# The first four x tiles of each feed-forward pass of a hybrid block quantised as one round of 1024 columns

## The chip, the cores and the metric

The kernel runs on one core of one Trainium2 chip. The metric is the device time of one execution in microseconds (us). Engines are named as in the profile: PE is TensorE's matmul, PEld its weight load, DVE VectorE, ACT ScalarE, POOL GpSimd, SP the engine that issues the DMAs.

## What is computed

Four sequences of 1024 tokens with 256 channels go through four residual steps:

```
x = x + attention(layernorm(x))     # 16 heads of 16, window of 64 keys
x = x + ffn(layernorm(x))
x = x + mixer(layernorm(x))         # time mixing with a decaying scan over each sequence
x = x + ffn(layernorm(x))           # the same weights as before

def fp4_quant_dequant(x):           # blocks of 16 along the last dim
    scale = maximum(max(abs(xb)) / 6, 1e-12)
    xn = xb / scale
    q = GRID[searchsorted(MID, abs(xn))] * sign(xn) * scale

def ffn(x):                         # 256 -> 2 x 704 -> 256; x, h and all weights quantised so
    h = silu(fp4_linear(x, w_gate)) * fp4_linear(x, w_up)
    return fp4_linear(h, w_down)
```

## The kernel before, in words

The 4096 tokens are 32 tiles of 128 rows that stay in SBUF (xres). Each engine has its own list of instructions, written out by hand in loops, and runs it in that order; semaphores are the only link between engines. Attention runs in turns s = 0 to 42 on every engine, each turn working on several tiles at different stages; the mixer runs in steps of 512 tokens, 8 chunks deep in a pipeline.

A feed-forward pass is a loop of steps too (ffn_pool L375, ffn_act L663, ffn_pe L944, ffn_dve L1313, each with a step function). A round g quantises, in one go, the 704 columns of h of tile g and the 256 columns of x of tile g + 4 (AHEAD = 4). The rounds -4 to -1 have no h yet: each handles the 256 columns of one x tile, 0 to 3. One round goes through: maxima of the blocks (DVE, maxima L1335), scale (POOL), its inverse (DVE, L1345), divide (POOL, L403), magnitude into PSUM banks 0 and 1 (ACT, L677), away and back, two instructions that round (DVE, L1353, L1362), scale_back (POOL, L412), turn, the transposes of 128 columns each into PSUM banks 2 and 3 (PE, L947), high and low, which split the result into two parts (ACT L687, DVE L1370). Then PE runs gate_up (L969) in three column parts A, B and C of 512, 512 and 384 columns, silu (ACT, L701) and product (DVE, L1383) give h, and down (L998) the output. Ahead of a round its x tile is normalised: stats and mean (DVE, L1316, L1329), rstd and shift (POOL, L378, L389), normalise (ACT, L666). Buffers go by g % 2. high(g) waits for the gate and up matmuls of tile g + 2, whose x parts lay in the buffers that it writes; silu of tile n waits for part B, part A of tile n + 1 for silu of tile n.

The stages overlap by lists: feed-forward step k of the first pass stands at the end of attention turn 36 + k for k = 0 to 6, on all engines (L556, L826, L1210, L1565). The last steps of the first pass hold the first mixer steps (mixer_at), and the last mixer steps hold the first steps of the second pass (ffn_at, L653, L934, L1282, L1665): DVE at mixer steps 8, 9, 11, 12, 12, POOL at 10, 10, 10, 11, 12, 12, ACT at 11, 11, 11, 12, 12, 13, PE at 13 five times.

Of attention these matter here. DVE's values_in (L1473) copies the values of tile s - 6 at the start of turn s; POOL's share_values (L485) of turn s passes on those of tile s - 5, so in POOL's turn 36 it waits for DVE's turn 37. POOL's first rstd of the first pass waits for all these copies (A["vcopy"]) as well. ACT's last exponential of a turn is exps(s - 8, 3), and the next turn begins with exps(s - 9, 0) (L781), on which PE's turn_probs(s - 8, 0) (L1133) of the turn before waits; it stands behind project_values(s - 5) (L1084) and ahead of the scores of the next tile in PE's order. The first magnitude of the first pass waits until the last scores have left PSUM (A["sub"]).

Of the kernel before, what the change touches and what calls it, by code (L numbers as in the profile page):

```python
# [21 lines left out]
P = 128  # L22
# [12 lines left out]
def hybrid_kernel(nc, x, a_wq, a_wk, a_wv, a_wo, k_init, v_init, time_decay, mix_k, mix_v, mix_r,  # L35
# [28 lines left out]
    with ExitStack() as ctx:  # L64
# [9 lines left out]

        xres = sb("xres", [P, NT * D])
# [85 lines left out]
        f_small = sb("f_small", [P, 2, 16], F32, sf)  # L161
        f_in = [sb(f"f_in{i}", [P, I + D], F32, sf) for i in range(2)]
        f_y = [sb(f"f_y{i}", [P, I + D], F32, sf) for i in range(2)]
        f_q = [sb(f"f_q{i}", [P, I + D], F32, sf) for i in range(2)]
        f_s = [sb(f"f_s{i}", [P, HB + XB], F32, sf) for i in range(2)]
        f_inv = sb("f_inv", [P, HB + XB], F32, sf)
        f_sg = sb("f_sg", [P, I], F32, sf)

        f_hi = [sb(f"f_hi{i}", [P, IC + DC, P], F32R, sf) for i in range(2)]
        f_lo = [sb(f"f_lo{i}", [P, IC + DC - 1, P], F32R, sf) for i in range(2)]  # L170
# [63 lines left out]
        AHEAD = 4  # L234
        LAST = IC + DC - 1
        m_banks = psum[:, 0:I + D]
# [4 lines left out]
        def joint(layer, g):  # L241

            return layer * (NT + AHEAD) + g + AHEAD + 1

        def cols_of(g):
            return slice(0 if g >= 0 else I, I + D if g + AHEAD < NT else I)

        def blocks_of(g):
            return slice(0 if g >= 0 else HB, HB + XB if g + AHEAD < NT else HB)

# [123 lines left out]

        def ffn_pool(pool, layer):  # L375
            base = layer * NT

            def rstd(n):  # L378
# [6 lines left out]
                pool.tensor_scalar(f_small[:, n % 2, 8:9], f_small[:, n % 2, 7:8], LN_EPS, None, ALU.add).then_inc(F["var"], 1)  # L385
                pool.wait_ge(F["var"], base + n + 1)
                pool.tensor_tensor(f_small[:, n % 2, 9:10], f_small[:, n % 2, 8:9], minus_half[:, :], ALU.pow).then_inc(F["rstd"], 1)

            def shift(n):  # L389
                if not 0 <= n < NT:  # L390
                    return
                pool.wait_ge(F["rstd"], base + n + 1)
                pool.tensor_scalar(f_small[:, n % 2, 10:11], f_small[:, n % 2, 6:7], f_small[:, n % 2, 9:10], -1.0,  # L393
                                   ALU.mult, ALU.mult).then_inc(F["shift"], 1)

            def scale(g):
                if not -AHEAD <= g < NT:
                    return
                b = blocks_of(g)
                pool.wait_ge(F["max"], joint(layer, g))  # L400
                pool.tensor_scalar(f_s[g % 2][:, b], f_s[g % 2][:, b], 1.0 / FP4_MAX, FP4_FLOOR, ALU.mult, ALU.max).then_inc(F["scale"], 1)

            def divide(g):  # L403
                if not -AHEAD <= g < NT:
# [4 lines left out]
                pool.tensor_tensor(blocks(f_y[g % 2][:, c]), blocks(f_in[g % 2][:, c]),  # L409
                                   per_block(f_inv[:, b], b.stop - b.start), ALU.mult).then_inc(F["y"], 1)  # L410

            def scale_back(g):  # L412
                if not -AHEAD <= g < NT:
# [3 lines left out]
                pool.tensor_tensor(blocks(f_q[g % 2][:, c]), blocks(f_q[g % 2][:, c]),  # L417
                                   per_block(f_s[g % 2][:, b], b.stop - b.start), ALU.mult).then_inc(F["z"], 1)
# [10 lines left out]
        def _(pool):  # L429
# [113 lines left out]

            ffn = ffn_pool(pool, 0)
            for s in range(NT + 11):
# [10 lines left out]
                if s in (36, 37, 38, 39, 40, 41, 42):  # L556
                    ffn(s - 36)
# [73 lines left out]

            def mix_step(s):
# [12 lines left out]

            mixer_at = (35, 36, 37, 40)
            for s in range(7, NT + 11):
# [5 lines left out]
            ffn_at = (10, 10, 10, 11, 12, 12)  # L653
# [5 lines left out]
            for s in range(len(ffn_at), NT + 11):  # L659
# [3 lines left out]
        def ffn_act(act, layer):  # L663
            base = layer * NT

            def normalise(n):  # L666
# [6 lines left out]
                wait(act, F["y"], joint(layer, g - 2))  # L673
# [1024 lines left out]
```

## Time and profile before

| | |
|---|---|
| median of three runs | 985.14 us (981.9 to 985.29) |
| profiled execution | 984.82 us |
| its span, first to last instruction | 983.0 us |
| mean granted TensorE clock | 0.964 of full |

How to read the rows below: a line of busy time by stage gives for each engine its busy us and its number of instructions in a stretch, and PEclk, the granted clock of TensorE as a share of full speed (0.50 is 1.2 GHz, 1.00 is 2.4 GHz). A line of a timeline gives the start in us from the span's start, the duration in us, the engine, the line of the code, the operation, what is written and read with its shape (partitions x elements), and in square brackets the idle time of that engine just before, with what ended it ("issue" is a wait for nothing that the profile shows). L258 to L260 are a helper that issues three matmuls, for gate, up, down and the projections alike; L1311 is a helper for all low parts.

### The profile page before, as it was taken

How to read it: one execution, taken by the hardware profiler on the slowest of the kernel's cores; microseconds unless marked ns; L12 is line 12 of the kernel's file. 1: busy time of each engine (PE TensorE's matmuls, PEld its weight loads, DVE VectorE, ACT ScalarE, POOL GpSimd, SP SyncE). 2: the span in 40 equal slices, each digit the busy share in tenths (PEclk: the TensorE clock that was granted, in tenths of full speed). 3: DMA queues.
4: the chain of work that ended last, by engine and by line, in shares of the span. 5: the costliest groups of instructions: out<-in, count | busy, mean ns of one | idle time of the engine just before them, and what ended most of it. 6: DMA issues, size and time to landing. Idle time of an engine off the chain costs nothing.

```text
span 983.0 us, 21543 instructions
## 1 busy us (share of the span) xinstructions
PE 897.8 (91%) x7942; PEld 735.2 (75%) x7942; DVE 823.9 (84%) x1402; ACT 540.8 (55%) x900; POOL 556.6 (57%) x755
## 2 busy tenths in 40 slices
PE   3799999999999777999999968999967799999998
PEld 2678888878888666989889865445536698988887
DVE  5578787877777749999999867999994999999986
ACT  2477777766766644444444447677833445444432
POOL 4435654522120247777777543578777777777753
PEclk8799999999999989999999998999987999999999
DMA  9100000000000000000000000000000000000001
GB/s 292 59 2 2 2 2 3 2 2 2 2 3 2 2 1 1 1 1 1 1 1 1 1 1 1 0 1 0 1 0 1 6 17 22 18 21 22 17 23 33
DMA packets 14630, 14.16 MB, mean 14 GB/s; under 512 B 2498, under 2 KB 14272, under 8 KB 14528
## 3 DMA queue, kind: packets, MB, share of 16 engines
q1 hardware_dynamic: 14528, 12.79, 4.2%
q8 instruction: 65, 1.06, 0.5%
q14 instruction: 37, 0.30, 0.1%
HBM read 8.59 MB, written 4.19 MB: 13 GB/s over the span
## 4 chain that ended last, share of the span: by engine, by line
PE 74%; DVE 9%; POOL 6%; issue 5%; ACT 4%; DMA 1%; DVEq 0%; SPq 0%; ACTq 0%; POOLq 0%
PE psum L258 16%; PE psum L260 14%; PE psum L259 14%; PE psum L1167 6%; PE psum L1244 6%; PE psum L966 5%; PE psum L1149 4%; PE psum L1128 3%; PE psum L1112 2%; POOL f_y L409 1%; POOL f_q L417 1%; DVE a_VB L1481 1%; ACT m_old L857 1%; PE psum L1179 1%; PE psum L1026 1%
## 5 line engine op out<-in xcount | busy, mean ns | idle before, releaser
L258 PE MATMUL psum<-guT_hi,f_hi 128*128 128x512 f32 (+1 forms) x384 | 156.3, 407 | 16.4 <-DVE f_lo L1311 13.5
L409 POOL TENSOR_TENSOR f_y<-f_in,f_inv 128x960 f32<-128x960 f32 (+2 forms) x72 | 118.5, 1645 | 57.7 <-DVE f_inv L1351 57.7
L260 PE MATMUL psum<-guT_hi,f_lo 128*128 128x512 f32 (+1 forms) x384 | 145.7, 379 | 0.0
L259 PE MATMUL psum<-guT_lo,f_hi 128*128 128x512 f32 (+1 forms) x384 | 145.6, 379 | 0.0
L417 POOL TENSOR_TENSOR f_q<-f_q,f_s 128x960 f32<-128x960 f32 (+2 forms) x72 | 118.5, 1646 | 5.0 <-DVE f_q L1367 5.0
L696 ACT ACTIVATE f_hi<-psum 128x1024 fp32r<-128x1024 f32 x56 | 57.5, 1026 | 89.0 <-PE psum L966 89.0
L674 ACT ACTIVATE f_in<-xres,f_small 128x256 f32<-128x256 f32 x64 | 38.5, 601 | 121.3 <-POOL f_small L393 121.3
L258 PEld LDWEIGHTS psum<-guT_hi,f_hi 128*128 128x128 f32 x384 | 73.0, 190 | 38.1 <-DVE f_lo L1311 21.0
L1487 DVE TENSOR_REDUCE a_max<-psum 128x4 f32<-128x512 f32 x128 | 84.6, 683 | 17.9 <-PE psum L1128 17.9
L786 ACT ACTIVATE a_E<-a_E 128x512 f32<-128x512 f32 x128 | 76.9, 627 | 37.0 <-DVE a_E L1496 36.5
L258 PE MATMUL psum<-dnT_hi,f_hi 128*128 128x256 f32 x320 | 92.1, 288 | 3.8 <-DVE xres L1395 3.8
L794 ACT ACTIVATE a_PT<-psum 128x512 f32<-128x512 f32 x128 | 72.5, 592 | 41.0 <-PE psum L1149 40.9
L467 POOL TENSOR_SCALAR a_small<-a_small 128x1 f32<-128x1 f32 x32 | 7.1, 221 | 152.1 <-DVE a_small L1464 151.9
L259 PE MATMUL psum<-dnT_lo,f_hi 128*128 128x256 f32 x320 | 91.3, 285 | 0.0
L260 PE MATMUL psum<-dnT_hi,f_lo 128*128 128x256 f32 x320 | 90.9, 284 | 0.0
L1311 DVE TENSOR_TENSOR f_lo<-psum,f_hi 128x896 fp32r<-128x896 f32 (+2 forms) x72 | 70.9, 984 | 19.3 <-ACT f_hi L699 11.1
L1496 DVE TENSOR_TENSOR a_E<-psum,a_max 128x512 f32<-128x512 f32 x128 | 84.5, 661 | 0.0
L1342 DVE TENSOR_REDUCE f_s<-f_in 128x60 f32<-128x960 f32 (+2 forms) x72 | 74.8, 1039 | 8.7 <-POOL f_q L417 8.4
L260 PEld LDWEIGHTS psum<-guT_hi,f_lo 128*128 128x128 f32 x384 | 72.7, 189 | 11.9
L1149 PE MATMUL psum<-ident,a_E 128*128 128x128 f32 x512 | 74.2, 278 | 6.4 <-ACT a_E L786 6.4
L259 PEld LDWEIGHTS psum<-guT_lo,f_hi 128*128 128x128 f32 x384 | 73.0, 190 | 8.9
L966 PE MATMUL psum<-ident,f_q 128*128 128x128 f32 x512 | 69.7, 277 | 7.5 <-DVE f_hi L1311 4.9
(212 smaller groups left out, 2617.6 us busy)
## 6 DMA issues: line engine op xcount, KB each, us to landing
xres<-in_L_attn_a_x_dram SPq DMA_DIRECT2D x8, 512.0 KB, 6.1
out_dram<-xres SPq DMA_DIRECT2D x32, 128.0 KB, 1.7
dn_nat<-in_L_ffn_w_down_dram SPq DMA_DIRECT2D x1, 704.0 KB, 9.7
gu_nat<-in_L_ffn_w_gate_dram SPq DMA_DIRECT2D x1, 640.0 KB, 7.1
gu_nat<-in_L_ffn_w_up_dram SPq DMA_DIRECT2D x1, 640.0 KB, 8.1
aq_nat<-in_L_attn_a_Wq_dram SPq DMA_DIRECT2D x1, 256.0 KB, 3.8
ak_nat<-in_L_attn_a_Wk_dram SPq DMA_DIRECT2D x1, 256.0 KB, 4.4
av_nat<-in_L_attn_a_Wv_dram SPq DMA_DIRECT2D x1, 256.0 KB, 4.7
```

The costliest lines, as they stand in the source:

```text
L258: pe.matmul(dst, lhs[0], rhs[0], start=first, stop=False)
L259: pe.matmul(dst, lhs[0], rhs[1], start=False, stop=False)
L260: return pe.matmul(dst, lhs[1], rhs[0], start=False, stop=last)
L409: pool.tensor_tensor(blocks(f_y[g % 2][:, c]), blocks(f_in[g % 2][:, c]), per_block(f_inv[:, b], b.stop - b.start), ALU.mult).then_inc(F[" ...
L417: pool.tensor_tensor(blocks(f_q[g % 2][:, c]), blocks(f_q[g % 2][:, c]), per_block(f_s[g % 2][:, b], b.stop - b.start), ALU.mult).then_inc ...
L786: act.activation(part, part, ACT.Exp).then_inc(A["exp"], 1)
L794: act.activation(a_PT[:, j * HQ:(j + 1) * HQ, :], bank[PT_BANK[j]][:, :].rearrange("p (h t) -> p h t", h=HQ), ACT.Copy).then_inc(A["pev"], 1)
L966: m = pe.transpose(t_banks[:, c, :], f_q[g % 2][:, o:o + P], ident[:, :])
L1149: m = pe.transpose(bank[PT_BANK[j]][:, i * P:(i + 1) * P], a_E[n % 2][:, j * HQ + i, :], ident[:, :])
L1342: dve.tensor_reduce(f_s[g % 2][:, b], blocks(f_in[g % 2][:, c]), AX_X, ALU.max, apply_absolute_value=True).then_inc(F["max"], 1)
L1487: dve.tensor_reduce(a_max[n % 2][:, j * HQ:(j + 1) * HQ], bank[j][:, :].rearrange("p (h k) -> p h k", h=HQ), AX_X, ALU.max).then_inc(A["ma ...
L1496: dve.tensor_tensor(a_E[n % 2][:, j * HQ:(j + 1) * HQ, :], bank[j][:, :].rearrange("p (h k) -> p h k", h=HQ), a_max[n % 2][:, j * HQ:(j + ...
```

## The change

The rounds -4 to -1 become one round, still called -4, with the columns of the x tiles 0 to 3 side by side: 1024 columns, 64 blocks, eight transposes. is_round names the rounds that there are. To let four tiles be normalised ahead of it, f_small has four slots instead of two, and the pass has three more steps: stats, mean, rstd, shift and normalise of the tiles 0 to 3 stay in the steps n to n + 2, everything else, those of the later tiles too, moves three steps on. The two buffers of f_in, f_y, f_q, f_s, f_hi and f_lo become one tile each of twice the width; the wide round lies in its first 1024 columns (or eight blocks of 128), where round 0 lies too, so high(0) now waits for the gate and up matmuls of tile 3, where it waited for those of tile 2. The lists of places have three more entries each, and the mixer's places in the first pass are three steps later, which are the same steps.

```diff
+        def is_round(g):
+            return g == -AHEAD or 0 <= g < NT
+        def width(g):
+            return AHEAD * D if g < 0 else I + D if g + AHEAD < NT else I
         def joint(layer, g):
-            return layer * (NT + AHEAD) + g + AHEAD + 1
+            return layer * (NT + 1) + (g + 2 if g >= 0 else 1 if g >= -AHEAD else 0)
...
+        def early_or_late(operation, n):
+            if n < AHEAD:
+                operation(n)
+            if n - 3 >= AHEAD:
+                operation(n - 3)
...
             def step(s):
-                scale_back(s - 9)
-                rstd(s - 2)
-                shift(s - 2)
-                scale(s - 7)
-                divide(s - 7)
+                scale_back(s - 12)
+                early_or_late(rstd, s - 2)
+                early_or_late(shift, s - 2)
+                scale(s - 10)
+                divide(s - 10)
...
+            ffn_at = (36, 36, 36, 36, 36, 36, 38, 39, 40, 41, 42)      # POOL, first pass
-                if s in (36, 37, 38, 39, 40, 41, 42):
-                    ffn(s - 36)
+                for k, at in enumerate(ffn_at):
+                    if s == at:
+                        ffn(k)
-            ffn_at = (10, 10, 10, 11, 12, 12)                          # POOL, second pass
+            ffn_at = (8, 8, 8, 8, 8, 9, 11, 12, 12)
...
             def high(g):
-                if not -AHEAD <= g < NT:
+                if not is_round(g):
                     return
                 act.wait_ge(F["T"], joint(layer, g))
-                wait(act, F["dn"], base + g - 1)
-                wait(act, F["guC"], base + min(g - 1 + AHEAD, NT))
+                wait(act, F["dn"], base + max(g - 1, 0))
+                wait(act, F["guC"], base + (min(max(g - 1, 0) + AHEAD, NT) if g >= 0 else 0))
                 if g < 0:
-                    act.activation(f_hi[g % 2][:, IC - 1:LAST, :], t_banks[:, IC - 1:LAST, :], ACT.Copy).then_inc(F["hi"], 1)
+                    act.activation(f_hi2[:, 0:AHEAD * DC, :], t_banks, ACT.Copy).then_inc(F["hi"], 1)
...
             def step(s):
-                normalise(s - 2)
-                high(s - 9)
-                silu(s - 6)
-                magnitude(s - 7)
+                early_or_late(normalise, s - 2)
+                high(s - 12)
+                silu(s - 9)
+                magnitude(s - 10)
...
+            ffn_at = (35, 35, 36, 36, 37, 37, 39, 40, 40, 41)          # ACT, first pass
-            ffn_at = (11, 11, 11, 12, 12, 13)                          # ACT, second pass
+            ffn_at = (9, 9, 9, 10, 10, 10, 12, 13, 13)
...
             def step(s):
-                turn(s - 8)
-                gate_up(s - 5, "B")
-                gate_up(s - 5, "C")
-                gate_up(s - 4, "A")
-                down(s - 9)
+                turn(s - 11)
+                gate_up(s - 8, "B")
+                gate_up(s - 8, "C")
+                gate_up(s - 7, "A")
+                down(s - 12)
...
+            ffn_at = (40, 40, 40, 40, 40, 40, 40, 40, 41, 42)          # PE, first pass
-            ffn_at = (13, 13, 13, 13, 13)                              # PE, second pass
+            ffn_at = (13, 13, 13, 13, 13, 13, 13, 13)
...
             def step(s):
-                low_last(s - 9)
-                product(s - 6)
-                mean(s - 1)
-                maxima(s - 6)
-                away(s - 7)
-                inverse(s - 6)
-                residual(s - 10)
-                back(s - 7)
-                stats(s)
-                low(s - 8)
+                low_last(s - 12)
+                product(s - 9)
+                early_or_late(mean, s - 1)
+                maxima(s - 9)
+                away(s - 10)
+                inverse(s - 9)
+                residual(s - 13)
+                back(s - 10)
+                early_or_late(stats, s)
+                low(s - 11)
...
+            ffn_at = (33, 33, 34, 34, 35, 38, 39, 40, 41, 42)          # DVE, first pass
-            ffn_at = (8, 9, 11, 12, 12)                                # DVE, second pass
+            ffn_at = (6, 6, 7, 7, 8, 11, 12, 13)
```

The entry k of such a list (from 0) is the turn or mixer step at whose end step k stands. In the diff the words behind # that name an engine are added here.

## Rows read from the trace of the kernel before

**Rows 1.** The profile's first part: busy us, share of the span, instructions.

```profile
PE 897.8 (91%) x7942; PEld 735.2 (75%) x7942; DVE 823.9 (84%) x1402; ACT 540.8 (55%) x900; POOL 556.6 (57%) x755
```

**Rows 2.** Busy time by stage: stretch, its us, engines, PEclk, DMA share, GB/s.

```profile
300.00:350.00 50.00, 42.49 (x672) 35.01 (x668) 33.56 (x78) 28.94 (x57) 8.20 (x21) 0.93 0.01 2
...
400.00:450.00 50.00, 50.00 (x317) 44.90 (x316) 48.68 (x72) 23.33 (x29) 37.24 (x46) 1.00 0.00 1
...
650.00:700.00 50.00, 46.85 (x146) 25.53 (x145) 49.53 (x50) 37.92 (x70) 38.28 (x39) 0.97 0.00 1
```

**Rows 3.** Timeline of ACT around attention's turns 36, 37 and 39.

```profile
309.02 0.63 ACT L786 ACTIVATE a_E<-a_E 128x512 f32<-128x512 f32 x1 [0.22 <-DVE a_E L1496]
311.26 0.63 ACT L786 ACTIVATE a_E<-a_E 128x512 f32<-128x512 f32 x1 [1.61 <-DVE a_E L1496]
...
338.72 0.39 ACT L685 ACTIVATE psum<-f_y 128x256 f32<-128x256 f32 x1 [1.81 <-DVE a_E L1496]
339.05 0.61 ACT L786 ACTIVATE a_E<-a_E 128x512 f32<-128x512 f32 x1
```

**Rows 4.** Timeline of POOL, 313 to 323 us.

```profile
313.50 0.40 POOL L492 COPY a_VA<-a_VB 64x256 f32<-64x256 f32 x1 [8.68 <-DVE a_VB L1481]
313.95 0.40 POOL L494 COPY a_VA<-a_VB 64x256 f32<-64x256 f32 x1
321.59 0.21 POOL L385 TENSOR_SCALAR f_small<-f_small 128x1 f32<-128x1 f32 x1 [7.24 <-DVE f_small L1333]
...
322.56 0.27 POOL L393 TENSOR_SCALAR f_small<-f_small 128x1 f32<-128x1 f32 x1
```

**Rows 5.** Timeline of DVE: its copy of the values at the start of turns 34 and 37.

```profile
284.33 0.42 DVE L1481 COPY a_VB<-psum 128x256 f32<-128x256 f32 x1 [0.86 <-PE psum L260]
...
313.01 0.42 DVE L1481 COPY a_VB<-psum 128x256 f32<-128x256 f32 x1 [0.52 <-PE psum L260]
```

**Rows 6.** Timeline of PE, end of turn 36.

```profile
312.81 0.60 PE L1149 MATMUL psum<-ident,a_E 128*128 128x128 f32 x4
```

**Rows 7.** Busy time in stretches of two us at the mixer's end, columns as above.

```profile
732.00:734.00 2.00, 0.00 (x0) 0.00 (x0) 0.57 (x3) 0.37 (x1) 1.36 (x4) 0.50 0.00 0
...
744.00:746.00 2.00, 2.00 (x7) 1.60 (x6) 1.38 (x5) 0.90 (x2) 1.88 (x4) 0.64 0.00 0
```

**Rows 8.** Timeline of PE, the restart at the mixer's end.

```profile
739.61 6.56 PE L1258 MATMUL psum<-boT,m_w 128*128 128x256 f32 x16 [10.17 <-issue]
```

**Rows 9.** Timeline of all engines: narrow and wide forms in the first pass's start.

```profile
350.40 0.25 DVE L1351 RECIPROCAL f_inv<-f_s 128x16 f32<-128x16 f32 x1 [1.10 <-POOL f_s L401]
...
351.18 0.41 DVE L1311 TENSOR_TENSOR f_lo<-psum,f_hi 128x256 fp32r<-128x256 f32 x1
...
373.23 1.09 PE L966 MATMUL psum<-ident,f_q 128*128 128x128 f32 x8 [0.36 <-POOL f_q L417]
...
374.93 1.01 ACT L696 ACTIVATE f_hi<-psum 128x1024 fp32r<-128x1024 f32 x1
...
377.21 1.07 DVE L1311 TENSOR_TENSOR f_lo<-psum,f_hi 128x896 fp32r<-128x896 f32 x1
```

**Rows 10.** Timeline of PE and DVE: marks of the first pass's start.

```profile
351.73 0.77 PE L258 MATMUL psum<-guT_hi,f_hi 128*128 128x512 f32 x1 [2.45 <-DVE f_lo L1311]
...
360.80 0.89 DVE L1389 TENSOR_TENSOR f_in<-f_sg,psum 128x704 f32<-128x704 f32 x1 [1.42 <-ACT f_sg L706]
...
366.82 1.15 DVE L1342 TENSOR_REDUCE f_s<-f_in 128x60 f32<-128x960 f32 x1 [0.52 <-POOL f_q L417]
...
376.45 0.34 PE L260 MATMUL psum<-guT_hi,f_lo 128*128 128x384 f32 x1
```

**Rows 11.** Timeline of DVE in the mixer, steps 7, 8 and 9.

```profile
654.63 2.01 DVE L1606 TENSOR_TENSOR_SCAN m_den<-td,m_den,m_ek 128x512 f32<-128x512 f32 x1 [0.47 <-ACT m_ek L874]
...
686.64 0.36 DVE L1327 BATCH_NORM_STATS2 f_small<-xres 128x6 f32<-128x256 f32 x1
...
702.79 0.12 DVE L1333 BATCH_NORM_AGGREGATE f_small<-f_small 128x2 f32<-128x6 f32 x1
```

More of the change, by code:

```diff
@@ L630, in residual, with once @@
                 pool.tensor_tensor(x, x, m_o[:, 2 * h:2 * h + 2, :].rearrange("p i d -> p (i d)"), ALU.add).then_inc(MH["res"][h], 1)
+            done = set()
+            def once(operation, *which):
+                if (operation, which) not in done:
+                    done.add((operation, which))
+                    operation(*which)
             def mix_step(s):
@@ L643, in mix_step @@
                 weigh_value(s - 4, 0)
-            mixer_at = (35, 36, 37, 40)
-            for s in range(7, NT + 11):
+            mixer_at = (38, 39, 40, 43)
+            for s in range(11, NT + 14):
                 ffn(s)
@@ L658, in _ @@
                         ffn(k)
-            for s in range(len(ffn_at), NT + 11):
+            for s in range(len(ffn_at), NT + 14):
                 ffn(s)
@@ L902, in copy_out, with once @@
                                ACT.Copy).then_inc(MH["oc"][h], 1)
+            done = set()
+            def once(operation, *which):
+                if (operation, which) not in done:
+                    done.add((operation, which))
+                    operation(*which)
             def mix_step(s):
@@ L924, in mix_step @@
                 old(s - 3, 2, 0)
-            mixer_at = (38, 38, 38, 38, 40)
-            for s in range(7, NT + 11):
+            mixer_at = (41, 41, 41, 41, 43)
+            for s in range(10, NT + 14):
                 ffn(s)
@@ L939, in _ @@
                         ffn(k)
-            for s in range(len(ffn_at), NT + 11):
+            for s in range(len(ffn_at), NT + 14):
                 ffn(s)
@@ L958, in turn @@
                 wait(pe, F["lo"], joint(layer, g - 1))
-                wait(pe, F["lo2"], base + g)
-                moves = []
+                wait(pe, F["lo2"], base + max(g, 0))
+                moves = [(c * P, c) for c in range(AHEAD * DC)] if g < 0 else []
                 if g >= 0:
                     moves += [(c * P, c) for c in range(IC - 1)] + [(I - P, LAST)]
-                if g + AHEAD < NT:
+                if 0 <= g and g + AHEAD < NT:
                     moves += [(I + c * P, IC - 1 + c) for c in range(DC)]
                 for o, c in moves:
-                    m = pe.transpose(t_banks[:, c, :], f_q[g % 2][:, o:o + P], ident[:, :])
+                    m = pe.transpose(t_banks[:, c, :], f_q[:, cols_of(g).start + o:cols_of(g).start + o + P], ident[:, :])
                 m.then_inc(F["T"], 1)
@@ L1260, in project_out, with once @@
                 m.then_inc(MH["o"][h], 1)
+            done = set()
+            def once(operation, *which):
+                if (operation, which) not in done:
+                    done.add((operation, which))
+                    operation(*which)
             def mix_step(s):
@@ L1272, in mix_step @@
                 project(s - 4, 1, 0)
-            mixer_at = (38, 38, 38, 38, 40)
-            for s in range(7, NT + 11):
+            mixer_at = (41, 41, 41, 41, 43)
+            for s in range(10, NT + 14):
                 ffn(s)
@@ L1287, in _ @@
                         ffn(k)
-            for s in range(len(ffn_at), NT + 11):
+            for s in range(len(ffn_at), NT + 14):
                 ffn(s)
@@ L1639, in inverse, with once @@
                 dve.reciprocal(m_rec[:, c, :], m_dd[:, c, :]).then_inc(MC["rec"][c], 1)
+            done = set()
+            def once(operation, *which):
+                if (operation, which) not in done:
+                    done.add((operation, which))
+                    operation(*which)
             def mix_step(s):
@@ L1655, in mix_step @@
                 inverse(s - 4, 1)
-            mixer_at = (33, 35, 36, 40)
-            for s in range(7, NT + 11):
+            mixer_at = (36, 38, 39, 43)
+            for s in range(10, NT + 14):
                 ffn(s)
@@ L1670, in _ @@
                         ffn(k)
-            for s in range(len(ffn_at), NT + 11):
+            for s in range(len(ffn_at), NT + 14):
                 ffn(s)
```

118 lines of the change are left out of this document (66 added, 52 removed).

## The prediction

> **What bounds the kernel now.** The first thing to read is the busy time of the engines [rows 1]: TensorE 91% of the span, VectorE 84%. That is an average over stages, so the next view is busy time by stage [rows 2]. Between 400 and 450 us, in the steady part of the first feed-forward pass, TensorE is busy all 50 us at full clock: nothing done on another engine moves that stretch. Between 650 and 700 us, in the mixer, VectorE has 49.53 of 50 us: there any VectorE instruction added is paid for. Between 300 and 350 us, where attention runs out and the pass warms up, no engine is full (TensorE 42.49, VectorE 33.56) and the clock is 0.93 of full: this stretch hangs on who waits for whom. The change touches the two warm-ups only, so the questions are when the first tile's gate and up matmuls begin, and what the moved instructions do to the stage they are laid into. For that I read the timelines of the engines one by one, with the code's order of the queues beside them.
>
> **The change part by part.** Everything is summed against the profiled execution, 984.82 us (span 983.0), which is 0.32 under the median of the three runs shown, 985.14.
>
> *ScalarE's normalisations move from turns 38 to 41 of attention to turns 36 and 37.* This is the largest term. A turn's feed-forward part stands at its end, so the first two normalisations now follow the last exponential of turn 36, which starts at 309.02 and lasts 0.63; in the kernel before, the next thing there is the first exponential of turn 37, at 311.26 [rows 3]. A normalisation waits for its shift from POOL. POOL does all four rstd and shift at the end of its own turn 36, and in that turn it first shares the values of tile 31: the two copies at 313.50 and 313.95, the latter done at 314.35 [rows 4], which wait for VectorE's copy at 313.01 [rows 5], the first work of VectorE's turn 37. POOL's three small operations for one tile run from 321.59 to 322.83, 1.24 us, in the kernel before [rows 4]. So the first shift is there at 314.35 + 0.05 + 1.24 = 315.65, the second 1.3 later at 316.95, the second normalisation ends 0.6 after that, at 317.55, and only then can ScalarE run the exponential that stood at 311.26. TensorE needs it for the transposes at 312.81 [rows 6]: they start at 317.55 + 0.63 + 0.05 = 318.23, 5.4 later. Behind them, in TensorE's order, stand the scores of the next tile, and everything of attention after that; nothing can overtake, and the values of tile 31, which POOL's copies need, come ahead of the wait, so it ends by itself. Bounds: 4.9 (copies and shifts a little quicker, VectorE's earlier turns unmoved) to 5.9. I take **+5.4**.
>
> *TensorE's clock after that wait.* The wait makes an idle stretch of over 5 us where TensorE had none of over 1 us. In the idle stretch that began near 729.5 us and lasted 10.17 us [rows 8], the granted clock was 0.50 (the 1.2 GHz level) from 732 us on, and after the restart at 739.61 it was still 0.64 in the mean of 744 to 746 [rows 7]: some 5 us of work at half clock. Such 5 us hold 2.5 us of work at full clock. Lower bound 0 (the clock holds, or the other engines are slower than TensorE anyway), upper 2.9. The work behind the wait is dense in TensorE, so I stay near the top: **+2.0**.
>
> *VectorE's statistics move from turns 36 to 39 to turns 33 to 35.* One tile's statistics and mean cost 0.36 and 0.12 [rows 11]. Two tiles' worth at the end of turn 34 is about 1.0 with the small waits between, and VectorE then idles 0.86 ahead of its next copy [rows 5]: 0.15 shows. Turns 33 and 35 have less and hide it. **+0.15** (0 to 0.5). What leaves turns 36 and 37 leaves idle time there.
>
> *Round -4 becomes 1024 wide, at its old place in the end of attention.* The magnitude of 0.39 at 338.72 becomes about 1.03, like ScalarE's 1024-wide copy of 1.01 [rows 9], and the exponential at 339.05 [rows 3], on which the last attention tile hangs, starts 0.65 later. Then, in a row ahead of the first gate matmul at 351.73 [rows 10]: eight transposes (1.09) for two, +0.8; a high part of 1.01 for one of 256 columns (near that magnitude's 0.39), +0.6; a low part at 1.20 (1.07 for 896 columns, 0.41 for 256) for 0.41, +0.8 [rows 9]. Against these 2.2 stands that the low part was held back in VectorE's order by the reciprocal of round -3, which waited 1.10 for POOL [rows 9], with the narrow instructions around it; without them some 1.45 comes back. So the first gate matmul is 0.65 + 0.75 = 1.4 later. Ahead of the first product at 360.80 [rows 10] the two transposes and the high part of round -3 fall away, 0.35 of their 0.27 and 0.39. **+1.05** at that product; bounds -0.5 (all the narrow waits come back) and +2.9 (none does).
>
> *Rounds -3 to -1 are gone.* In the kernel before, the maxima of round 1 at 366.82 waited for POOL's scale-back of round -1 [rows 10]; without it round 0 goes on about 0.7 sooner. But the four x tiles now lie in the buffer that round 0 writes, so its high part waits for the last gate and up of tile 3, not of tile 2: that matmul ends at 376.45 + 0.34 = 376.79 [rows 10], where the high part started at 374.93 and the low part at 377.21 [rows 9]. 376.79 + 1.03 puts the low part at 377.9, 0.7 later. **0** (-0.7 to +0.7).
>
> *The second pass.* Its statistics move from mixer steps 8 to 12 into steps 6 to 8, where VectorE is full: +0.85 and +0.9 in steps 6 and 7, less an idle 0.47 behind step 6, less 0.5 that steps 8 and 9 lose [rows 11]: +0.8. POOL's four shifts (4 x 1.24, 5 us) move to steps 8 and 9, where POOL is busy only 38.28 of 50 us [rows 2]; ScalarE's normalisations come after these shifts in time, so no wait like that of the first pass arises. The wide warm-up costs as in the first pass, without the exponential: +0.7. **+1.5** (-1 to +3).
>
> The sum is 5.4 + 2.0 + 0.15 + 1.05 + 0 + 1.5 = **10.1 us**; 984.82 + 10.1 = 994.9, and on the median 995.2. I say 995.
>
> The Trainium skill, Perfetto Trace Analysis, section Optimizing Scalar/DVE Operations, has a rule for each side: grouping into larger operations helps throughput on a saturated engine, and where ScalarE and VectorE only leave bubbles on others, breaking instructions up lets work finish sooner. By the second half the wide warm-up is a loss by itself, which is how the terms of 1.05 and 0.7 above came out of the rows, and the sum stays 994.9; by the first half it would be the second rival's 977. No run so far shows a wide warm-up.
>
> **The rivals.** *ScalarE's wait is covered.* If the shifts are ready when ScalarE comes (the overlap really at the old places, POOL's copies not ahead of them), the first two terms go and 2.7 stays: 987.8. Against it stands the order of the code with [rows 4, 5]; the point is whether the first shift is there by 310.6, and 315.65 is 5 us past that.
>
> *The grouped instructions pay.* Three rounds of five VectorE instructions of about 0.4 each are 6 us per pass less, widening the fourth is 4 more: 2 per pass if the widening counts, 6 if the end of the other stage hides it. Middle, twice: -8, so 977. For it: the wait on round -1 in [rows 10] and the 1.10 in [rows 9]. Against it: the first product hangs on round -4 alone, and the first wait must be covered as well. It decides if round 0 starts over 2 us earlier than now.
>
> *The clock stays low through the rest of attention.* The 19 us from 318 to 337 hold 16 us of TensorE's work by the busy share of [rows 2]; at half clock that is 16 us more, half of it within the present waits, so 8 more: 1003. Against it stands the recovery in [rows 7].
>
> **How the numbers follow.** Forecast 0.80, covered wait 0.09, grouped gain 0.05, low clock 0.06. A measurement of this kernel can tell about 0.5%, 4.9 us, from no change. Of the forecast's 0.80 some 0.04 ends under 990.1 (all terms but the first at their low ends); of the covered wait's 0.09, 0.02 is above. So slower 0.76 + 0.02 + 0.06 = 0.84, same 0.04 + 0.07 = 0.11, faster 0.05. The terms' ends are 4.9 + 0 + 0 - 0.5 - 0.7 - 1 = 2.7 and 5.9 + 2.9 + 0.5 + 2.9 + 0.7 + 3 = 15.9; not all fall on one side together, so the range is 988 to 1001. It leaves out most of the covered wait, the gain and the low clock, with a little of the forecast.
>
> **What would show it.** Right, if ScalarE's first normalisation shows a wait of about 6 us for POOL's shift near 310 to 316, TensorE's transposes behind it start near 318 after some 5 us idle, the clock is 0.50 for a few us after, and the first gate matmul comes near 360.5 instead of 351.73; if round 0's high part starts with the end of tile 3's gate and up; if the second pass's first product is 1 to 2 us later by its own stage. Wrong, if no wait stands ahead of that normalisation, if the delay is gone by the first gate matmul, or if the steady pass has another period.

## The result, and the profile after

The changed kernel takes **996.33 us** (median of 4 runs, 993.29 to 997.96); the kernel before 983.86 (4 runs). The ratio is **1.0124, 95% interval 1.0092 to 1.0157**: 12.2 us slower. The profiled execution took 996.29 us with a span of 994.5, at a mean clock of 0.965. The forecast was slower, 995.0 within 988 to 1001.

Busy time of the engines over the whole span, then in the stretches of [rows 2] (same columns):

```profile
PE 897.1 (90%) x7942; PEld 738.4 (74%) x7942; DVE 824.2 (83%) x1372; ACT 539.9 (54%) x888; POOL 559.6 (56%) x737
```

```profile
300.00:350.00 50.00, 38.46 (x582) 30.83 (x579) 32.22 (x63) 28.08 (x53) 9.61 (x19) 0.88 0.01 2
...
400.00:450.00 50.00, 50.00 (x315) 44.96 (x315) 48.80 (x74) 22.88 (x30) 37.01 (x47) 1.00 0.01 1
...
650.00:700.00 50.00, 44.13 (x137) 23.74 (x136) 49.93 (x57) 35.11 (x65) 39.63 (x41) 0.97 0.00 1
```

VectorE has 30 instructions fewer, and yet no less busy time (824.2 for 823.9). From 300 to 350 us TensorE does 38.46 us of work for 42.49, at a clock of 0.88 for 0.93: time is lost there. From 650 to 700 us VectorE has no idle left, and still the mixer takes longer, as is seen below.

ScalarE's timeline at attention's turn 36 (start, us, instruction, idle before and what ended it), which answers to [rows 3]:

```profile
308.68 0.63 ACT L821 ACTIVATE a_E<-a_E 128x512 f32<-128x512 f32 x1 [0.21 <-DVE a_E L1553]
315.42 0.60 ACT L709 ACTIVATE f_in<-xres,f_small 128x256 f32<-128x256 f32 x1 [6.12 <-POOL f_small L417]
316.67 0.60 ACT L709 ACTIVATE f_in<-xres,f_small 128x256 f32<-128x256 f32 x1 [0.65 <-POOL f_small L417]
317.18 0.61 ACT L821 ACTIVATE a_E<-a_E 128x512 f32<-128x512 f32 x1
```

The exponential that stood 2.24 us behind the last one of turn 36 now stands 8.50 behind it. POOL's timeline says why: the copies of turn 36 come first, then one shift after another, each tile taking 1.3 us (answering to [rows 4]):

```profile
313.16 0.39 POOL L516 COPY a_VA<-a_VB 64x256 f32<-64x256 f32 x1 [8.69 <-DVE a_VB L1538]
313.61 0.40 POOL L518 COPY a_VA<-a_VB 64x256 f32<-64x256 f32 x1
314.09 0.22 POOL L409 TENSOR_SCALAR f_small<-f_small 128x1 f32<-128x1 f32 x1
...
315.06 0.26 POOL L417 TENSOR_SCALAR f_small<-f_small 128x1 f32<-128x1 f32 x1
...
316.37 0.26 POOL L417 TENSOR_SCALAR f_small<-f_small 128x1 f32<-128x1 f32 x1
```

TensorE's transposes behind that exponential, which answer to [rows 6], and the clock by stretches of two us:

```profile
317.84 1.11 PE L1193 MATMUL psum<-ident,a_E 128*128 128x128 f32 x4 [5.21 <-ACT a_E L821]
```

```profile
312.00:314.00 2.00, 0.63 (x6) 0.42 (x4) 0.42 (x1) 0.00 (x0) 0.78 (x2) 1.00 0.00 0
314.00:316.00 2.00, 0.00 (x0) 0.00 (x0) 0.00 (x0) 0.58 (x1) 1.56 (x6) 0.63 0.01 4
316.00:318.00 2.00, 0.16 (x1) 0.16 (x2) 0.00 (x0) 1.35 (x4) 1.58 (x5) 0.50 0.00 0
318.00:320.00 2.00, 2.00 (x14) 1.17 (x14) 0.10 (x1) 1.76 (x5) 1.04 (x3) 0.50 0.00 0
320.00:322.00 2.00, 2.00 (x37) 1.00 (x34) 0.32 (x1) 0.90 (x2) 0.00 (x0) 0.66 0.00 0
322.00:324.00 2.00, 1.88 (x22) 1.67 (x23) 1.97 (x4) 0.73 (x2) 0.00 (x0) 1.00 0.00 0
```

TensorE stands still for 5.21 us, the granted clock falls to 0.50 (the 1.2 GHz level) in that idle time, and four transposes that took 0.60 take 1.11. The first gate matmul comes at 359.67 (before at 351.73, [rows 10]).

In the mixer the rows to read are VectorE's reciprocals, which overwrite what POOL's ratio (m_w) still has to read. POOL, then VectorE, at the end of mixer step 8:

```profile
693.92 0.24 POOL L409 TENSOR_SCALAR f_small<-f_small 128x1 f32<-128x1 f32 x1
694.25 1.58 POOL L411 TENSOR_TENSOR f_small<-f_small,minus_half 128x1 f32<-128x1 f32 x1
695.93 1.80 POOL L417 TENSOR_SCALAR f_small<-f_small 128x1 f32<-128x1 f32 x1
697.81 1.13 POOL L409 TENSOR_SCALAR f_small<-f_small 128x1 f32<-128x1 f32 x1
699.03 0.57 POOL L411 TENSOR_TENSOR f_small<-f_small,minus_half 128x1 f32<-128x1 f32 x1
...
701.01 0.27 POOL L417 TENSOR_SCALAR f_small<-f_small 128x1 f32<-128x1 f32 x1
...
701.63 2.48 POOL L650 TENSOR_TENSOR m_w<-m_num,m_rec 128x512 f32<-128x512 f32 x2
```

```profile
694.27 1.18 DVE L1666 TENSOR_TENSOR_SCAN m_num<-td,m_kv 128x512 f32<-128x512 f32 x1
...
702.99 3.35 DVE L1699 RECIPROCAL m_rec<-m_dd 128x512 f32<-128x512 f32 x1 [2.89 <-POOL m_w L650]
```

Three tiles' rstd and shift take POOL 7.4 us, from 693.92 to 701.28, because the first ones, beside VectorE's scans, take up to 1.80 instead of 0.27. POOL's ratio starts behind them, and the reciprocal waits 2.89 us.

### The profile page after: what moved, and what is told of

It is laid out like the page before. It is cut to its first block and busy times, and to the rows that moved or that the text cites. A ratio compares the mean times of both kernels' runs of the same rounds, so it can differ in the third digit from the quotient of the medians.

```text
span 994.5 us, 21441 instructions
## 1 busy us (share of the span) xinstructions
PE 897.1 (90%) x7942; PEld 738.4 (74%) x7942; DVE 824.2 (83%) x1372; ACT 539.9 (54%) x888; POOL 559.6 (56%) x737
## 5 line engine op out<-in xcount | busy, mean ns | idle before, releaser
L277 PEld LDWEIGHTS psum<-guT_hi,f_lo 128*128 128x128 f32 x384 | 73.9, 193 | 11.5
```

What stands on the lines that cost most here:

```text
L277: return pe.matmul(dst, lhs[1], rhs[0], start=False, stop=last)
```

## The experiments

Traces are compared by two marks. **First silu**: the start of the first silu of the first pass, counted from the last exponential of turn 36 of the same trace (50.99 us in the kernel before, 360.01 - 309.02). **Mixer**: how far the start of the last group of reciprocals (step 11 of VectorE's list) falls back against the third reciprocal, compared with the kernel before (99.05 us there, from 626.64 to 725.69). Experiments 8, 10, 11 and 12 keep the lists of the kernel before, and their marks still differ from it by up to 0.85 and 0.60, so a difference of that size says nothing by itself.

| kernel | first silu | mixer | time | ratio to before, 95% |
|---|---|---|---|---|
| changed kernel | +8.02 | +4.75 | 996.33 | 1.0124 (1.0092 to 1.0157) |
| 1 e1_act_late | +0.51 | +6.37 | 988.97 | 1.0053 (1.0036 to 1.0069) |
| 2 e2_mixer_late | +7.70 | +2.88 | 994.73 | 1.0102 (1.0077 to 1.0126) |
| 3 e3_fill | +7.65 | +3.74 | 993.03 | 1.0096 (1.0071 to 1.0120) |
| 4 e7_before_wait | +6.09 | -0.01 | 990.03 | 1.0063 (1.0041 to 1.0085) |
| 5 e4_spread | +0.83 | +0.48 | 982.86 | 0.9999 (0.9985 to 1.0013) |
| 6 e5_spread_stats | +0.85 | -0.31 | 983.80 | 1.0007 (0.9989 to 1.0025) |
| 7 e6_other_slot | +7.78 | +4.78 | 993.73 | 1.0093 (1.0076 to 1.0110) |
| 8 e8_before_layout | -0.13 | +0.59 | 980.84 | 0.9979 (0.9964 to 0.9994) |
| 9 e9_spread_slot | +1.36 | +0.09 | 981.95 | 0.9981 (0.9969 to 0.9994) |
| 10 e10_small_only | -0.06 | +0.60 | 979.89 | 0.9970 (0.9949 to 0.9991) |
| 11 e11_inv_64 | -0.85 | +0.21 | 983.91 | 1.0001 (0.9990 to 1.0012) |
| 12 e12_inv_72 | -0.13 | 0.00 | 980.05 | 0.9963 (0.9947 to 0.9978) |

**1. The first pass's normalisations later** (ScalarE's list in the changed kernel):

```diff
-            ffn_at = (35, 35, 36, 36, 37, 37, 39, 40, 40, 41)
+            ffn_at = (35, 35, 37, 37, 38, 38, 39, 40, 40, 41)
```

> The changed kernel with one list altered: ScalarE's four normalisations of the first pass stand at the ends of turns 37, 37, 38, 38 of attention instead of 36, 36, 37, 37. Theory (the wait for POOL's shifts at turn 36, and the half clock behind it, are the cost in the first pass): the wait of 6.12 us ahead of the first normalisation goes to under 0.5, no granted clock of 0.50 is seen between 312 and 324 us, the first product of the first pass comes 6 to 7 us sooner than in the changed kernel (from 368.5 to about 362), about 1 us later than before, and the time is 989 to 990.5 against 996.3. Rival, the wait only uncovers another one behind it (the wide round itself is late): the first product stays near 368 and the time at 996. Rival, the clock costs nothing: 5.4 sooner only, 991.

The wait is gone, and so is the low clock behind it. ScalarE, and the stretches of two us:

```profile
317.36 0.63 ACT L821 ACTIVATE a_E<-a_E 128x512 f32<-128x512 f32 x1 [0.49 <-DVE a_E L1553]
317.90 1.08 ACT L709 ACTIVATE f_in<-xres,f_small 128x256 f32<-128x256 f32 x2
```

```profile
314.00:316.00 2.00, 2.00 (x30) 1.61 (x14) 1.49 (x3) 0.47 (x2) 1.55 (x6) 1.00 0.02 4
316.00:318.00 2.00, 1.91 (x62) 1.76 (x61) 2.00 (x5) 1.51 (x4) 1.65 (x5) 1.00 0.03 8
318.00:320.00 2.00, 2.00 (x26) 1.97 (x24) 2.00 (x5) 1.71 (x4) 0.34 (x2) 1.00 0.00 0
```

The first silu is 7.51 sooner than in the changed kernel, the time 7.0 us less by the ratios (0.0071 x 984; the two intervals together leave 3.6 either way). So, by the medians, the place of four instructions in one list carries more than half of the result. The wide round with everything in it leaves 0.51 at the first silu, and 1.9 at the silu of tile 8 (from the first silu to that one it takes 52.85 us here, 51.48 in the kernel before).

**2. The second pass's shifts and normalisations late, all in one step** (POOL's list, then ScalarE's):

```diff
-            ffn_at = (8, 8, 8, 8, 8, 9, 11, 12, 12)
+            ffn_at = (10, 10, 10, 10, 10, 10, 11, 12, 12)
-            ffn_at = (9, 9, 9, 10, 10, 10, 12, 13, 13)
+            ffn_at = (11, 11, 11, 11, 11, 11, 12, 13, 13)
```

> The changed kernel with two lists of the second pass altered: POOL's rstd and shift of the tiles 0 to 3 all stand at the end of mixer step 10 (instead of steps 8 and 9), ScalarE's four normalisations at the end of step 11 (instead of 9 and 10); VectorE's statistics stay in steps 6 to 8. Theory (POOL's small instructions in steps 8 and 9 and ScalarE's in steps 9 and 10 hold up the mixer's ratios and mixes, on which VectorE then waits): from step 8 to step 10 the offset against the kernel before no longer grows from 7.6 to 10.8, the last product of the mixer's stage is 2.5 to 4 us sooner, and the time is 992.5 to 994. Rival, VectorE's own statistics and the contention on the port are the cost wherever POOL's instructions stand: the offset still grows by some 3 us or the same is lost in steps 11 to 13, and the time stays at 996.

Between steps 8 and 10 the mixer no longer falls back: counted from turn 36's exponential, the first reciprocal of step 8 is +8.87 and the second of step 10 +8.18 behind the kernel before, against +7.93 and +11.10 in the changed kernel. But the wait comes again behind step 10: POOL does the four tiles there, the last shift starting at 734.45 with the ratio behind it, and VectorE's next reciprocal shows

```profile
736.40 6.57 DVE L1699 RECIPROCAL m_rec<-m_dd 128x512 f32<-128x512 f32 x2 [2.54 <-POOL m_w L650]
```

Both theories hold in part: the wait is where POOL's shifts are bunched, in whichever step. The time, 2.2 us under the changed kernel's by the ratios, is within its uncertainty (4 either way).

**3. TensorE kept busy through the wait** (ahead of the transposes at turn 36, in the changed kernel; the added work is not part of the computation):

```diff
+                if j == 0 and n == 28:
+                    pe.wait_ge(A["pev"], NQ * (n - 1) + PT_PLACE[2])
+                    for i in range(32):
+                        pe.transpose(bank[PT_BANK[0]][:, 0:P], ident[:, :], ident[:, :])
                 pe.wait_ge(A["exp"], NQ * n + PT_PLACE[j])
```

> The changed kernel with 32 transposes of a constant put into TensorE's order just ahead of the transposes that wait for ScalarE at turn 36; what they write is overwritten at once. The wait itself stays; TensorE is busy for some 4.4 of its 5 us. Theory (the half clock behind the wait costs 1.5 to 2 us by itself): the granted clock stays above 0.9 from 314 to 324 us, the transposes of turn 36 start at the same place (317.9), and the first gate matmul and the first product come 1.3 to 2 us sooner; the time is 994.5 to 995. Rival, the clock costs nothing there because the other engines set the pace: no change, 996.3.

Stretches of this kernel at the wait and at attention's end:

```profile
314.00:316.00 2.00, 1.92 (x18) 1.68 (x16) 0.00 (x0) 0.60 (x1) 1.65 (x5) 1.00 0.01 4
316.00:318.00 2.00, 0.36 (x3) 0.36 (x4) 0.00 (x0) 1.54 (x4) 1.55 (x6) 1.00 0.00 0
318.00:320.00 2.00, 2.00 (x45) 1.01 (x43) 0.42 (x1) 2.00 (x6) 0.86 (x3) 1.00 0.04 8
...
350.00:354.00 4.00, 3.93 (x66) 3.50 (x64) 0.02 (x1) 0.78 (x2) 0.00 (x0) 0.50 0.00 0
354.00:358.00 4.00, 2.40 (x10) 2.00 (x10) 1.00 (x3) 0.81 (x1) 0.00 (x0) 0.50 0.00 0
```

The clock stays at 1.00 behind the wait. The last pair of exponentials of attention starts 37.72 us after that of turn 36 instead of 39.78: 2.06 back, which is what the prediction gave the clock. But by the first silu only 0.37 of it is left. Low stretches stand between these two marks in the kernel before (0.50 from 340 to 346 and from 350 to 356), the changed kernel and experiment 1 too. Here they last longer: from 350 to 358 the clock is 0.50, where the changed kernel has 0.74 and 0.69. So the low clock behind the wait costs its 2 us up to attention's end. That the longer low stretch took most of it back is argued from its place, and whether the filling causes that stretch was not tried. The time (993.03) is lower than the expected 994.5 to 995, and its interval overlaps the changed kernel's.

**4. The wait alone, in the kernel before** (narrow rounds kept; lists of POOL, ScalarE, VectorE, for its steps 0 to 6; TensorE's is as it was):

```diff
-                if s in (36, 37, 38, 39, 40, 41, 42):
-                    ffn(s - 36)
+            ffn_at = (36, 36, 36, 39, 40, 41, 42)
+            ffn_at = (36, 36, 36, 39, 40, 41, 42)
+            ffn_at = (34, 35, 38, 39, 40, 41, 42)
```

> The kernel before, all its narrow rounds kept, with lists for the first pass altered so that only the normalisation of tile 0 stands at ScalarE's turn 36 (its statistics at VectorE's turns 34 and 35, its shift at POOL's turn 36). Theory (that order alone makes the wait, the wide round has no part in it): ScalarE waits some 4.9 to 6 us for POOL's shift, one normalisation less than in the changed kernel makes the delay of turn 36 some 4.9 instead of 6.3 us, the clock behind it falls to 0.50 and costs 1.5 to 2 more; the time is 984 + 6.5 = 990 to 991. Rival, the clock costs nothing: 988.9. Rival, the wait in the changed kernel comes from the four shifts one after another or from the wide round: under 986.

ScalarE, and the clock behind it:

```profile
313.99 0.60 ACT L676 ACTIVATE f_in<-xres,f_small 128x256 f32<-128x256 f32 x1 [6.12 <-POOL f_small L393]
314.50 0.61 ACT L788 ACTIVATE a_E<-a_E 128x512 f32<-128x512 f32 x1
```

```profile
314.00:316.00 2.00, 0.83 (x4) 0.84 (x5) 0.00 (x0) 2.00 (x4) 0.00 (x0) 0.50 0.00 0
316.00:318.00 2.00, 2.00 (x20) 0.82 (x26) 0.43 (x1) 1.76 (x5) 0.00 (x0) 0.50 0.00 0
318.00:320.00 2.00, 2.00 (x34) 0.97 (x19) 0.25 (x1) 0.22 (x1) 0.00 (x0) 0.51 0.00 0
```

The same 6.12 us, without any wide round: the exponential 5.02 later, the first silu 6.09 later, the time 6.2 us up by the ratio (6.5 expected). The wait belongs to the order of the lists. Of the 6.09, 1.07 came after the exponential, less than the 1.5 to 2 expected.

**5. One shift per mixer step** (experiment 1, with POOL's and ScalarE's lists of the second pass):

```diff
-            ffn_at = (8, 8, 8, 8, 8, 9, 11, 12, 12)
+            ffn_at = (7, 7, 7, 8, 9, 10, 11, 12, 12)
-            ffn_at = (9, 9, 9, 10, 10, 10, 12, 13, 13)
+            ffn_at = (9, 9, 9, 10, 11, 11, 12, 13, 13)
```

> The kernel of the first experiment (ScalarE's first-pass normalisations in turns 37 and 38), with the second pass altered as well: POOL does one rstd and shift at the end of each of the mixer steps 7, 8, 9, 10 instead of three in step 8 and one in 9; ScalarE's normalisations stand in steps 9, 10, 11, 11 instead of 9, 10, 10, 10. VectorE's list stays. In that first experiment the reciprocals of the mixer fell back against the kernel before by 6.4 us between the third and the fourteenth. Theory (several shifts in a row keep POOL from the ratio that VectorE's next reciprocal waits for, one per step has room in POOL's idle 2.8 us of a step): no reciprocal waits for POOL's ratio, the fall-back shrinks to 2 us, which are VectorE's own statistics, and the time is 985 to 986.5 against 989. Rival, the contention of POOL's small instructions with VectorE is the cost wherever they stand: the fall-back stays near 5 and the time at 988 to 989.

```profile
693.45 3.35 DVE L1699 RECIPROCAL m_rec<-m_dd 128x512 f32<-128x512 f32 x1 [0.37 <-POOL m_w L650]
...
708.71 3.35 DVE L1699 RECIPROCAL m_rec<-m_dd 128x512 f32<-128x512 f32 x1 [0.16 <-POOL m_w L650]
```

Of the mixer's 6.37 us (experiment 1) 0.48 stays, less than the 2 expected: VectorE falls back 2.0 us by step 8 and regains 1.7 of it by step 10. What it regains stands in the scans. In the kernel before, one of four scans of a step runs beside POOL's ratio, and both are slow; here the ratio comes behind the scans, and neither is. Kernel before, then this one:

```profile
704.53 2.05 POOL L623 TENSOR_TENSOR m_w<-m_num,m_rec 128x512 f32<-128x512 f32 x1 [3.03 <-DVE m_num L1606]
705.44 2.22 DVE L1606 TENSOR_TENSOR_SCAN m_num<-td,m_num,m_kv 128x512 f32<-128x512 f32 x1
```

```profile
704.99 1.26 DVE L1666 TENSOR_TENSOR_SCAN m_num<-td,m_num,m_kv 128x512 f32<-128x512 f32 x1
...
707.32 2.51 POOL L650 TENSOR_TENSOR m_w<-m_num,m_rec 128x512 f32<-128x512 f32 x2
```

The statistics that the kernel before has in steps 8 and 9 are gone from there as well. The time falls by 5.3 us more (0.0054 x 984, 2.1 either way) and is **that of the kernel before**. POOL's single shift in step 8 still takes 1.80, but there is room for one.

**6. VectorE's statistics one per step too** (experiment 5, POOL's shifts in steps 8, 9, 10, 10):

```diff
-            ffn_at = (6, 6, 7, 7, 8, 11, 12, 13)
+            ffn_at = (7, 8, 9, 10, 10, 11, 12, 13)
```

> The kernel of the one-per-step experiment, with VectorE's statistics of the tiles 0 to 3 also one per mixer step, 7 to 10, instead of two in step 6 and two in step 7 (and POOL's shifts in 8, 9, 10, 10). Theory (a tile's statistics and mean cost their 0.48 us of VectorE wherever it is full, so 1.9 for four): the fall-back in the mixer stays at 2 us, the time within 0.5 of the other, 985 to 986.5. Rival, it is the bunching of two a step that costs: the fall-back is under 1 us and the time 984 to 985.

The mixer is 0.8 better, the time not (1.0007 against 0.9999, within the intervals). The 2 us expected here and in experiment 5 for VectorE's own statistics did not show: with POOL's shifts spread, the mark is that of the kernel before, which has statistics in steps 8 and 9 too.

**7. The wide round's parts in the other buffer** (the low part's tile is one block longer):

```diff
-                return f_hi2[:, n * DC + c, :], f_lo2[:, n * DC + c, :]
+                return f_hi2[:, IC + DC + n * DC + c, :], f_lo2[:, LAST + n * DC + c, :]
-                wait(act, F["guC"], base + (min(max(g - 1, 0) + AHEAD, NT) if g >= 0 else 0))
+                wait(act, F["guC"], base + (min(g - 1 + AHEAD, NT) if g >= 1 else 0))
```

> The changed kernel with the high and low parts of the wide round in the second buffer (which round 1 writes) instead of the first (which round 0 writes), so that round 0's high part need not wait for the last gate and up of tile 3; everything else as in the change. The prediction put this wait at 0.7 us per pass, made good by the narrow rounds' end. Theory: round 0's high part follows its transposes, round 0's low part is about 0.7 us sooner in each pass than in the changed kernel, TensorE uses this, and the time is 994.5 to 995.5 against 996.3. Rival, TensorE is behind anyway at tile 3: no change of the third product's place, 996.3. Rival, the wait also lets TensorE's clock fall: 2 us or more sooner in one pass.

In the changed kernel round 0's high part waits for tile 3's gate and up in both passes:

```profile
383.79 1.02 ACT L731 ACTIVATE f_hi<-psum 128x1024 fp32r<-128x1024 f32 x1 [1.85 <-PE psum L277]
...
782.91 1.02 ACT L731 ACTIVATE f_hi<-psum 128x1024 fp32r<-128x1024 f32 x1 [3.42 <-PE psum L277]
```

With the other buffer both waits are gone: counted from its pass's first silu, that high part is 0.45 sooner in the first pass and 3.49 in the second. From its first silu to the silu of its tile 8 the second pass takes 51.25 us for 53.47 in the changed kernel; the first takes 52.08 for 51.29, no less. In time (993.73) the intervals overlap, so its worth is not settled by this run.

**8. The kernel before with the changed kernel's tile places** (two tiles larger, the added space unused):

```diff
-        f_small = sb("f_small", [P, 2, 16], F32, sf)
+        f_small = sb("f_small", [P, 4, 16], F32, sf)
-        f_inv = sb("f_inv", [P, HB + XB], F32, sf)
+        f_inv = sb("f_inv", [P, AHEAD * XB], F32, sf)
```

> The kernel before with two tiles of the feed-forward part made larger, as in the change (the small statistics from 2 to 4 slots, the inverse from 60 to 64 columns), nothing else: the added space is not used, but all tiles behind it lie at the changed kernel's places. In the four traces with the wide round a tile of the steady part takes 6.865 us, in the two with narrow rounds 6.90, with TensorE busy throughout in both. Theory (where the tiles lie makes the difference): 6.865 here too, 1.8 us in both passes together, 982 against 984. Rival, the order or phase of the instructions in the new loop makes it: 6.90 and 984.

A tile of the steady part takes 6.867 us in both passes for 6.900, and the time is 2.1 us less. So the change carries a gain that has nothing to do with rounds: its larger tiles move the others.

**9. Experiments 5 and 7 together.**

> The wide round with the lists of the one-per-step experiment (normalisations in turns 37 and 38, POOL's shifts in mixer steps 7 to 10) and its high and low parts in the second buffer, both edits together. That experiment gave 0.9999 of the time before; the second buffer took some 1 to 2 us off the changed kernel. Theory (both are independent): 0.998 to 0.999, some 981 to 982. Rival, the wait for tile 3's gate and up costs only where TensorE is at half clock, which the spread lists avoid: no difference, 1.000.

0.9981, as the theory had it; against experiment 5 the intervals overlap, but the traces point the same way: from the first silu to that of tile 8 it takes 50.63 us for 52.61 in the first pass and 50.81 for 51.54 in the second. The wide round at its best is no faster than the narrow rounds with the same enlarged tiles (0.9979 in experiment 8), within some 2 us.

**10 to 12. Which of the two larger tiles.** The kernel before, with f_small of four slots alone (10), with f_inv of 64 columns alone (11), of 72 (12):

```diff
-        f_inv = sb("f_inv", [P, HB + XB], F32, sf)
+        f_inv = sb("f_inv", [P, 72], F32, sf)
```

> The kernel before with the small statistics tile of four slots for two, 128 bytes more, nothing else: every later tile of the feed-forward part lies 128 bytes further. With both enlarged tiles a tile of the steady part took 6.867 us for 6.90. Theory (the 16 bytes of the inverse's tile make the difference, which move only the gate's, the high and the low tiles): 6.90 as before, ratio 1.000. Rival, the 128 bytes make it: 6.867, ratio 0.998.

> The kernel before with the inverse's tile of 64 columns for 60, 16 bytes more, nothing else: only the gate's tile, the high and the low parts lie further, by 16 bytes. Theory: 6.867 us per tile in the steady part of both passes, ratio 0.998, 2 us less than before. Rival, it is the 128 bytes: 6.90, ratio 1.000.

> The kernel before with the inverse's tile of 72 columns for 60, 48 bytes more, nothing else. Theory (any place that is a multiple of 32 bytes from that of the 64 columns does as well): 6.867 us per tile, ratio 0.998. Rivals: a still better place, 6.85 or less; or 6.90, if it was the one place that did it.

The theory of the 16 bytes fell both ways: the 128 bytes of f_small give 6.863 and 6.858 us per tile and 0.9970, the 16 bytes of f_inv 6.899 and 6.900 and 1.0001, and 48 bytes 6.824 in both passes and **0.9963**, the lowest ratio here, though its interval overlaps those of 8, 9 and 10. The groups of VectorE's instructions from 400 to 550 us (count, busy, mean ns) name the one whose length moves most, the residual; the kernel before, 10 and 12:

```profile
L1395 DVE TENSOR_TENSOR xres<-xres,psum 128x256 f32<-128x256 f32 x22 | 9.3, 421 | 0.0
```

```profile
L1395 DVE TENSOR_TENSOR xres<-xres,psum 128x256 f32<-128x256 f32 x22 | 9.1, 412 | 0.0
```

```profile
L1395 DVE TENSOR_TENSOR xres<-xres,psum 128x256 f32<-128x256 f32 x22 | 8.2, 372 | 0.0
```

The residual's own operands do not move in these runs: xres is declared ahead of the enlarged tiles, and the other operand is in PSUM. What else moved and how it reaches this instruction is not shown, so what rule ties these lengths to the places stays open.

## Why the prediction came out near, and where it was wrong

By ratios, the 12.2 us are 7.0 for the first pass's normalisations (changed kernel to experiment 1), 5.3 for the second pass's lists (1 to 5), 2.0 for the wide round itself (8 to 5) and -2.1 for the tile places (8); each of these is uncertain by 1.5 to 3.6. The two profiled executions, whose spans differ by 11.5, say the same from stage to stage: +8.0 by the first silu (counted from turn 36's exponential, which comes 0.3 sooner), -1.7 from there to the mixer's third reciprocal, +4.75 in the mixer, -0.3 to the second pass's first silu, +1.9 to the silu of its tile 8, -0.9 behind it. The prediction had 8.6 for the first of these, 1.5 for the second pass with the mixer, and nothing for the steady parts. That its total came so near is luck in part: too little in the mixer, too much in the first pass and a gain that it did not see partly cancelled.

- *ScalarE's wait, +5.4: right.* The transposes come 5.37 later, counted from turn 36's exponential (317.84 - 308.68 against 312.81 - 309.02). Experiment 4 makes the same wait without the change.
- *The clock, +2.0: right in place and size where it was put, too large in the sum.* Experiment 3 gives 2.06 at attention's end, and 0.37 at the first silu. What the first silu loses beyond the exponential's own delay is 1.25 between the changed kernel and experiment 1 (7.51 less 6.26) and 1.07 in experiment 4. The prediction added a low stretch as a cost of its own; in these traces it does not carry through in full to the first silu, and why is not shown.
- *The wide round in the first pass, +1.05:* 0.51 at the first silu with the wait out of the way (experiment 1), which the scatter of that mark does not tell from 1.05. Within the bounds.
- *Rounds -3 to -1 gone, 0:* the wait of round 0's high part on tile 3 is there, as the step said. But it is 1.85 and 3.42 us long where 0.7 was put. In the first pass the changed kernel shows no loss for it (51.29 us from the first silu to that of tile 8, 51.48 before), in the second 1.94 (53.47 for 51.53), which experiment 7 gives back. For the second pass this term was too small.
- *The second pass, +1.5: the step that failed.* The mixer alone gave 4.75, where 0.8 was put. The 0.7 put for the wide warm-up up to the first product did not show at its first silu (28.18 us behind the last group of reciprocals, 28.50 before). The step said that POOL's shifts are hidden because POOL is busy only 38.28 of 50 us [rows 2]. POOL runs in order, and the ratio behind the shifts is what the next reciprocal waits for; its room is the idle time ahead of the ratio in one step, not the share of a stage. The shifts were also priced at the 1.24 us of [rows 4], where VectorE was nearly idle; beside VectorE's scans the first one took 3.8 (693.92 to 697.73). In the changed kernel VectorE falls back 1.6 from its own statistics (to step 8), 1.7 behind POOL's shifts in step 8, 1.5 behind ScalarE's three normalisations ahead of step 10's mixes. ScalarE's were held for harmless because they come after the shifts; what came behind them in the list was not asked. The Trainium skill, SBUF — State Buffer, section SBUF: two separate sides, says that a VectorE instruction with two inputs in SBUF and a GpSimd instruction that reads SBUF take a shared port pair as a lock for a whole instruction; the rows agree in direction (1.58 beside a scan, 0.57 without), and a price from a quiet stretch should have been doubted for that.
- *The steady pass: wrong.* "Nothing done on another engine moves that stretch" rested on TensorE busy 50 of 50 us [rows 2]. In the changed kernel the period was 6.867 us in the first pass and 6.858 in the second instead of 6.900, and in the kernel before unused bytes took it to 6.824, with TensorE busy throughout in each. VectorE is nearly back to back there as well (48.68 of 50). The prediction named another period as a sign of being wrong, and it was one.
- *The rivals.* A covered wait is refuted by the 6.12 us. A clock that stays low through attention is too: it is 1.00 from 322 to 344. That the grouped instructions pay (977) is refuted by experiments 8 and 9: with the waits gone, wide and narrow rounds are level (0.9981 and 0.9979). The Trainium skill, Perfetto Trace Analysis, section Optimizing Scalar/DVE Operations, sets grouping for a saturated engine against breaking up where bubbles are caused; here the trace bears out neither: the fewer, wider instructions brought no gain that can be measured, and the bubbles came from where small instructions stood.

Why the first silu and the mixer differ by 1 to 2 us between kernels with equal lists there (the -0.85 of experiment 11, or the mixer's 4.75 and 6.37 in the changed kernel and experiment 1) was not pursued.

## What to carry to other kernels

When stages overlap by hand-written lists, a moved instruction costs what stands behind it on its engine: look up, for each queue, the next instruction that another engine waits for, and the idle time just ahead of that one; a busy share over a stage doesn't tell it. Moving small instructions, four of them a turn later and the others one per step into such gaps, brought the time back to that of the kernel before, with the large edit left in place. And undo the side effects of an edit one by one: two enlarged tiles were worth 2 us in the other direction.

## What the runs showed of the hardware, not expected

- Unused bytes ahead of a tile change the pace of a loop whose engines are full: 6.900, 6.863 and 6.824 us per tile for 0, 128 and 48 bytes (6.900 again for 16), with the 256-column residual at 421, 412 and 372 ns, though its own operands do not move.
- POOL's one-column instructions, 0.27 and 0.57 us in a quiet stretch, take 1.80 and 1.58 beside VectorE's scans, which keep 1.18 to 1.25 us there. Beside POOL's 128x512 ratio it is otherwise: a scan takes 2.22 us and the ratio 2.05, against 1.26 and 1.25 apart.
- The granted clock was 0.50 from 350 to 354 us in experiment 3 with TensorE busy 3.93 of 4 us: a low stretch is not seen in the busy share, only in the clock's column.
